# Earlier place for the inverse in a slot, and token gathers two blocks ahead, in a linear-attention and expert-FFN kernel on eight cores

### What does this kernel compute?

```python
# layernorm, then chunked delta-rule attention with 8 heads of 128 features
M = einsum('bhnid,bhnjd->bhnij', wk_beta, wk) * L_mask        # strictly lower triangle
A = solve_triangular(eye + M, eye, lower=True)                # the inverse
v = A @ v;  wk_cumdecay = A @ (wk_beta * dec_exp)
def step(S, inp):                                             # a scan over chunks
    v_new = v_i - wkcd_i @ S
    o_i = rk_i * exp(dec_i) @ S + attn @ v_new
    S_new = S * exp(dec_i[-1]) + (wk_i * dw).T @ v_new
x = x + (xn + (o * gate) @ W_out.T)
# layernorm again, then top-1 routing over 4 experts
top_expert = argmax(xn2 @ Wr + br)
out = relu(xn2 @ We1[e] + be1[e]) @ We2[e] + be2[e]           # e = top_expert of the token
x = x + out
```

### What was edited?

The inverse's steps move into the first half of a slot and use banks 4 and 5; the value products (pe_values), which held these banks, move to the end of the slot, just ahead of the key-state products. Of two masked-product chunks the first is done right after the slot's output, the other at the end. The orders of VectorE and ScalarE follow. In the expert part the token rows and biases of blocks 0 and 1 are gathered at the start, and those of block b+2 between the second-matmul weight gathers of block b; the two scatters of a block are spread over two pieces.

```diff
@@ prog_gpsimd
     for b in range(NB):
-        if b + 1 < NB:
-            if b >= 2:
-                eng.wait_ge(d_y(k, (b + 1) % 3), 32 * ((b - 2) // 3 + 1))
-            eng.wait_ge(k.sem.s_be2, b + 1)
-            if b >= 1:
-                eng.wait_ge(k.sem.s_relu, 32 * b)
-            gather_tokens(nc, eng, k, dr, b + 1, last_token, last_bias)
         for c in range(8):
+            if b > 0 and c < 2:
+                eng.wait_ge(k.sem.s_h1, 32 * b + 4 * c + 2)
+                eng.wait_ge(k.sem.s_y, 4 * b)
+                scatter_rows(nc, eng, k, out_d, b - 1, c, last_token)
...
             if b + 1 < NB:
                 eng.wait_ge(k.sem.s_h1, 32 * b + 4 * c + 4)
...
-            if c == 0 and b > 0:
-                eng.wait_ge(k.sem.s_y, 4 * b)
-                scatter_tokens(nc, eng, k, out_d, b - 1, last_token)
         for c in range(8):
...
+            if b + 2 < NB:
+                if c in (0, 2):
+                    if b >= 1:
+                        eng.wait_ge(d_y(k, (b + 2) % 3), 32 * ((b - 1) // 3 + 1))
+                    gather_rows(nc, eng, k, dr, b + 2, c // 2, last_token)
+                if c == 5:
+                    eng.wait_ge(k.sem.s_relu, 32 * b + 32)
+                    gather_bias1(nc, eng, k, dr, b + 2, last_bias)
+                if c == 7:
+                    eng.wait_ge(k.sem.s_be2, b + 2)
+                    gather_bias2(nc, eng, k, dr, b + 2, last_bias)
@@ prog_tensor, the slot loop
         pe_vnew(nc, eng, k, n)
+        if more:
+            pe_y16(nc, eng, k, m)
         if n in (2, 6):
             pe_gates(nc, eng, k, n // 4 + 2)
         if more:
-            pe_values(nc, eng, k, m)
+            pe_e2(nc, eng, k, m, 0)
+            pe_t16(nc, eng, k, m)
             pe_sup(nc, eng, k, n)
-            pe_e2(nc, eng, k, m, 0)
             pe_e2(nc, eng, k, m, 1)
+            pe_y32(nc, eng, k, m)
         pe_out(nc, eng, k, n)
+        for c in e1_chunks(n)[:1]:
+            pe_e1(nc, eng, k, c)
         if n in (2, 6):
             pe_decay(nc, eng, k, n // 4 + 2)
         if more:
+            pe_t1u1(nc, eng, k, m)
             pe_qb(nc, eng, k, m, 0)
             pe_qb(nc, eng, k, m, 1)
-            pe_y16(nc, eng, k, m)
+            pe_y64(nc, eng, k, m)
         if n > 0:
             pe_x2T(nc, eng, k, n - 1, 0)
-        if more:
-            pe_t16(nc, eng, k, m)
         pe_proj(nc, eng, k, n, 0)
         if more:
-            pe_y32(nc, eng, k, m)
+            pe_u2(nc, eng, k, m)
         pe_proj(nc, eng, k, n, 1)
-        if more:
-            pe_t1u1(nc, eng, k, m)
         if n > 0:
             pe_x2T(nc, eng, k, n - 1, 1)
         if more:
-            pe_y64(nc, eng, k, m)
+            pe_values(nc, eng, k, m)
             pe_ks(nc, eng, k, m)
         if n > 0:
             pe_router(nc, eng, k, n - 1)
-        if more:
-            pe_u2(nc, eng, k, m)
...
-        for c in e1_chunks(n):
+        for c in e1_chunks(n)[1:]:
             pe_e1(nc, eng, k, c)
```

More of the change, by code:

```diff
@@ L419, in prog_gpsimd @@
     last_token, last_weight, last_bias = eng.to_reg(2047), eng.to_reg(4095), eng.to_reg(511)
-    gather_tokens(nc, eng, k, dr, 0, last_token, last_bias)
-    for b in range(NB):
-        if b + 1 < NB:
-            if b >= 2:
-                eng.wait_ge(d_y(k, (b + 1) % 3), 32 * ((b - 2) // 3 + 1))
-            eng.wait_ge(k.sem.s_be2, b + 1)
-            if b >= 1:
-                eng.wait_ge(k.sem.s_relu, 32 * b)
-            gather_tokens(nc, eng, k, dr, b + 1, last_token, last_bias)
-        for c in range(8):
+    for u in range(2):
+        gather_rows(nc, eng, k, dr, 0, u, last_token)
+    gather_bias1(nc, eng, k, dr, 0, last_bias)
+    gather_bias2(nc, eng, k, dr, 0, last_bias)
+    for u in range(2):
+        gather_rows(nc, eng, k, dr, 1, u, last_token)
+    gather_bias1(nc, eng, k, dr, 1, last_bias)
+    for b in range(NB):
+        for c in range(8):
+            if b > 0 and c < 2:
+                eng.wait_ge(k.sem.s_h1, 32 * b + 4 * c + 2)
+                eng.wait_ge(k.sem.s_y, 4 * b)
+                scatter_rows(nc, eng, k, out_d, b - 1, c, last_token)
+            if b == 0 and c == 2:
+                eng.wait_ge(k.sem.s_be2, 1)
+                gather_bias2(nc, eng, k, dr, 1, last_bias)
             if b + 1 < NB:
@@ L442, in prog_gpsimd @@
                                              bounds_check=last_weight, oob_is_err=False).then_inc(d_w2(k, c), 16)
+            if b + 2 < NB:
[9 more added lines that the diff above has]
+                    gather_bias2(nc, eng, k, dr, b + 2, last_bias)
     eng.wait_ge(k.sem.s_y, 4 * NB)
-    scatter_tokens(nc, eng, k, out_d, NB - 1, last_token)
+    for u in range(2):
+        scatter_rows(nc, eng, k, out_d, NB - 1, u, last_token)
     for slot in range(3):
@@ L502, in pool_subst, with gather_rows, gather_bias1, gather_bias2 @@
     nc.gpsimd.memset(k.xs, 0.0).then_inc(k.sem.s_dw, 1)
[L505 to L509, removed]
+def gather_rows(nc, eng, k, dr, b, u, last_token):
+    nc.gpsimd.indirect_dma_start(out=k.x2g(b % 3, u), out_offset=None, in_=dr["x2d"][:],
+                                 in_offset=rows_at(k.slot_u[:, 2 * b + u:2 * b + u + 1]),
+                                 bounds_check=last_token, oob_is_err=False).then_inc(d_xg(k, b % 3), 16)
+def gather_bias1(nc, eng, k, dr, b, last_bias):
     nc.gpsimd.indirect_dma_start(out=k.be1g(b % 2), out_offset=None, in_=dr["be1t"][:], in_offset=rows_at(k.bidx_u[:, b:b + 1]),
                                  bounds_check=last_bias, oob_is_err=False).then_inc(d_be1(k, b % 2), 16)
+def gather_bias2(nc, eng, k, dr, b, last_bias):
     nc.gpsimd.indirect_dma_start(out=k.be2g, out_offset=None, in_=dr["be2t"][:], in_offset=rows_at(k.bidx_u[:, b:b + 1]),
                                  bounds_check=last_bias, oob_is_err=False).then_inc(k.sem.d_be2, 16)
[L516 to L520, removed]
+def scatter_rows(nc, eng, k, out_d, b, u, last_token):
+    nc.gpsimd.indirect_dma_start(out=out_d[:], out_offset=rows_at(k.slot_u[:, 2 * b + u:2 * b + u + 1]),
+                                 in_=k.x2g(b % 3, u, 0, 1024), in_offset=None,
+                                 bounds_check=last_token, oob_is_err=False).then_inc(d_y(k, b % 3), 16)
 def prog_tensor(nc, eng, k):
@@ L557, in prog_tensor @@
     pe_y64(nc, eng, k, 0)
+    pe_u2(nc, eng, k, 0)
+    eng.wait_ge(k.sem.d_ww, 16)
+    pe_values(nc, eng, k, 0)
     pe_ks(nc, eng, k, 0)
-    pe_u2(nc, eng, k, 0)
     pe_rows(nc, eng, k, 1)
@@ L792, in pe_y16 @@
     eng.wait_ge(k.sem.s_ins, n + 1)
-    pe_clear(eng, k, W3)
+    pe_clear(eng, k, 4)
     m, t = hv(k.mnT[n % 6]), k.tb[n % 2].rearrange("p (h q s) -> p h q s", h=8, q=4)
     for h in range(H):
-        mm = nc.tensor.matmul(k.pk[W3][:, h * 64:(h + 1) * 64].rearrange("p (q s) -> p q s", q=4), m[:, h, :], t[:, h, :, 0:16], start=True, stop=True)
+        mm = nc.tensor.matmul(k.pk[4][:, h * 64:(h + 1) * 64].rearrange("p (q s) -> p q s", q=4), m[:, h, :], t[:, h, :, 0:16], start=True, stop=True)
     mm.then_inc(k.sem.s_y16, 1)
-    k.clear[W3] = (k.sem.s_y16v, n + 1)
+    k.clear[4] = (k.sem.s_y16v, n + 1)
 def pe_t16(nc, eng, k, n):
@@ L804, in pe_t16 @@
     u, y = hv(k.ub[n % 2]), k.y16.rearrange("p (h q s) -> p h q s", h=8, q=4)
-    pe_clear(eng, k, B)
+    pe_clear(eng, k, 5)
     for h in range(H):
-        mm = nc.tensor.matmul(k.pk[B][:, h * 64:(h + 1) * 64].rearrange("p (q s) -> p q s", q=4), u[:, h, :], y[:, h, :, 0:16], start=True, stop=True)
+        mm = nc.tensor.matmul(k.pk[5][:, h * 64:(h + 1) * 64].rearrange("p (q s) -> p q s", q=4), u[:, h, :], y[:, h, :, 0:16], start=True, stop=True)
     mm.then_inc(k.sem.s_t16, 1)
-    k.clear[B] = (k.sem.s_t16v, n + 1)
-    pe_clear(eng, k, W3)
+    k.clear[5] = (k.sem.s_t16v, n + 1)
+    pe_clear(eng, k, 4)
     u4 = k.ub[n % 2].rearrange("p (h q s) -> p h q s", h=8, q=4)
     for h in range(H):
-        mm = nc.tensor.matmul(k.pk[W3][:, h * 64:(h + 1) * 64].rearrange("p (q s) -> p q s", q=4), hv(k.y16)[:, h, :], u4[:, h, :, 16:32], start=True, stop=True)
+        mm = nc.tensor.matmul(k.pk[4][:, h * 64:(h + 1) * 64].rearrange("p (q s) -> p q s", q=4), hv(k.y16)[:, h, :], u4[:, h, :, 16:32], start=True, stop=True)
     mm.then_inc(k.sem.s_u16, 1)
-    k.clear[W3] = (k.sem.s_u16v, n + 1)
+    k.clear[4] = (k.sem.s_u16v, n + 1)
 def pe_y32(nc, eng, k, n):
     eng.wait_ge(k.sem.s_t16v, n + 1)
-    pe_clear(eng, k, A)
+    pe_clear(eng, k, 5)
     m, t = hv(k.mnT[n % 6]), k.tb[n % 2].rearrange("p (h a b) -> p h a b", h=8, b=64)
     for h in range(H):
-        mm = nc.tensor.matmul(k.pk[A][:, h * 64:(h + 1) * 64].rearrange("p (a b) -> p a b", b=32), m[:, h, :], t[:, h, :, 0:32], start=True, stop=True)
+        mm = nc.tensor.matmul(k.pk[5][:, h * 64:(h + 1) * 64].rearrange("p (a b) -> p a b", b=32), m[:, h, :], t[:, h, :, 0:32], start=True, stop=True)
     mm.then_inc(k.sem.s_y32, 1)
-    k.clear[A] = (k.sem.s_y32v, n + 1)
+    k.clear[5] = (k.sem.s_y32v, n + 1)
 def pe_t1u1(nc, eng, k, n):
```

(95 more changed lines are left out.)

11 lines of the change are left out of this document (4 added, 7 removed).

### What did one profiled run look like?

One profiled execution on the slowest core, in us unless ns is written; L12 is line 12 of the kernel. 1 busy time (PEld: TensorE's weight loads), 2 busy tenths in 40 slices (PEclk: granted clock), 3 DMA queues, 4 the chain that ended last, 5 costly groups with the idle time before them and its releaser, 6 DMA issues.

```text
span 1350.2 us, 22811 instructions; the slowest of 8 cores (1320.5 to 1350.2 us)
## 1 busy us (share of the span) xinstructions
PE 1063.0 (79%) x8188; PEld 710.6 (53%) x8188; DVE 435.5 (32%) x956; ACT 476.3 (35%) x940; POOL 421.4 (31%) x482
## 2 busy tenths in 40 slices
PE   1645557688787788762999999399979996999995
PEld 1424345455455455451766757175838663766662
DVE  6675746566666554544010110011010101010100
ACT  2226254466555456420413314031405121423220
POOL 3142332227323522103342424042414431342200
PEclk9966877798788888865999999699989997998886
DMA  5641567653990110075710599859958993110000
GB/s 130 125 75 37 77 77 114 92 82 73 120 119 33 49 48 33 32 231 179 231 55 2 127 167 172 167 130 215 184 123 178 205 174 94 48 47 1 1 1 0
DMA packets 49802, 136.65 MB, mean 101 GB/s; under 512 B 23152, under 2 KB 24096, under 8 KB 41504
## 3 DMA queue, kind: packets, MB, share of 16 engines
q0 software_dynamic: 39616, 94.29, 40.3%
q1 hardware_dynamic: 10080, 40.91, 10.0%
HBM read 427.84 MB, written 36.72 MB: 344 GB/s over the span
## 4 chain that ended last, share of the span: by engine, by line
PE 59%; DVE 11%; ACT 9%; issue 7%; DMA 5%; another core or an unknown queue 4%; POOL 2%; DVEq 2%; ACTq 1%; POOLq 0%; SPq 0%
PE pq L911 22%; PE pq L927 21%; PE pq L786 5%; DMA arena<-x2d,slot_u 4%; ACT arena L1576 3%; PE pq L880 2%; ACT arena L1580 2%; DMA x2d<-arena 2%; DVE arena L1059 1%; DVE arena L1209 1%; ACT arena L1551 1%; PE pq L940 1%; DVE arena L1221 1%; DVE arena L1259 1%
## 5 line engine op out<-in xcount | busy, mean ns | idle before, releaser
L927 PE MATMUL pq<-arena 128*128 128x512 bf16 x1408 | 325.0, 393 | 0.0
L911 PE MATMUL pq<-arena 128*128 128x256 bf16 x2816 | 322.1, 279 | 0.9 <-DVE arena L1404 0.9
L1501 ACT ACTIVATE arena<-pq,arena 128x256 bf16<-128x256 f32 x352 | 167.7, 476 | 395.0 <-PE pq L911 394.6
L911 PEld LDWEIGHTS pq<-arena 128*128 128x128 bf16 x2816 | 281.8, 100 | 41.8 <-issue 1.5
L927 PEld LDWEIGHTS pq<-arena 128*128 128x128 bf16 x1408 | 141.0, 101 | 170.9 <-issue 43.3
L1404 DVE COPY arena<-pq 128x1024 bf16<-128x1024 bf16 x22 | 15.2, 692 | 506.8 <-PE pq L940 506.8
L441 POOL DMA_INDIRECT arena<-we2t,widx_u x80 | 79.2, 990 | 263.3 <-PE pq L927 257.8
L433 POOL DMA_INDIRECT arena<-we1t,widx_u x80 | 79.8, 997 | 132.9 <-PE pq L911 125.0
L467 POOL TENSOR_TENSOR arena<-arena 128x1024 bf16<-128x1024 bf16 x16 | 31.6, 1976 | 255.9 <-PE pq L719 239.9
L786 PE MATMUL pq<-arena 128*128 128x512 bf16 x256 | 77.5, 458 | 0.1
L1049 DVE TENSOR_TENSOR arena<-pq,arena 128x512 f32<-128x512 f32 x44 | 27.3, 684 | 141.0 <-PE pq L927 141.0
(11 more groups left out here) (220 smaller groups left out, 1450.5 us busy)
## 6 DMA issues: line engine op xcount, KB each, us to landing
arena<-x SPq DMA_DIRECT2D x29, 512.0 KB, 4.3
x2d<-arena SPq DMA_DIRECT2D x16, 513.0 KB, 5.1
w1b<-we1t POOLq DMA_DIRECT2D x16, 512.0 KB, 16.1
w2b<-we2t POOLq DMA_DIRECT2D x16, 512.0 KB, 20.6
arena<-w1b SPq DMA_DIRECT2D x8, 1024.0 KB, 17.3
arena<-w2b SPq DMA_DIRECT2D x8, 1024.0 KB, 20.9
arena<-wwT POOLq DMA_DIRECT2D x1, 2048.0 KB, 21.0
arena<-woT POOLq DMA_DIRECT2D x1, 2048.0 KB, 17.6
```

What stands on the lines that cost most here:

```text
L911: mm = nc.tensor.matmul(pk[i % 3][:, 0:256], k.w1(c)[:, kc, fi * 128:(fi + 1) * 128], k.xhT(b % 2)[:, kc, :], start=(kc == 0), stop=(kc == ...
L927: mm = nc.tensor.matmul(pk[4 + u * 2 + jh][:, 0:512], k.h1(c * 4 + fs)[:, u * 128:(u + 1) * 128], k.w2(c)[:, fs, jh * 512:(jh + 1) * 512], ...
L1501: s.activation(k.h1(f), k.pk[(b * 32 + f) % 3][:, 0:256], AF.Relu, bias=k.be1g(b % 2)[:, f:f + 1]).then_inc(k.sem.s_relu, 1)
```

### How long did it take before?

| | |
|---|---|
| time, median of 3 | 1348.45 us (1346.84 to 1356.24) |
| the profiled execution | 1352.06 us |
| its span, slowest core (core 1) | 1350.2 us |
| spans of the others | 1320.5 to 1344.8 us |
| mean granted clock, die 0 and die 1 | 0.871 and 0.895 |
| core 1, 150 to 590 us (slots): PE busy, granted clock | 331.41 us, 0.84 |
| core 1, 640 to 1190 us (blocks): PE busy, granted clock | 504.05 us, 0.96 |
| core 1, 1190 to 1330 us (last blocks): PE busy, granted clock | 140.00 us, 0.83 |
| PE idle in 640 to 1190 us, cores 0 to 7 | 44.9, 46.0, 50.7, 52.1, 32.1, 40.4, 42.2, 41.8 us |

### Faster or slower?

Change in run time: -4.5%.

The kernel after takes 1291.22 us (median of 10 runs) against 1348.46 us before; the ratio is 0.9551 with a 95% interval of 0.9519 to 0.9584, so 57 us are gone by the medians and 60 by the ratio. Two of the ten runs of the kernel after (1384.87 and 1398.77 us) and one of the kernel before (1464.81 us) took much longer, at a lower granted clock on one die in the two runs of the kernel after, and the ratio leaves such runs out. The forecast was 1301 us in a range of 1272 to 1328.

A forecast was written before the change was run, and what follows sets the result against it. The prediction took TensorE, not always fed, to bound both changed parts. From 1348 us it took 32 for the expert part and 20 for the slots and added 5 for clock: about 1301 us, range 1272 to 1328.

The forecast's parts named there:

- Tokens no longer wait behind weights: Expert part, core 1: tokens gathered two blocks ahead no longer wait behind weight gathers; 35 of 51 us go.
- the leftover of the first two: Expert part, core 1: wait for second-matmul weights remaining in blocks from 808.64 and about 946; some 10 us, then none.
- The other cores idle as much, so they gain the same way: Expert part: the other cores idle 32 to 52 us in the same stretch, so the slowest core gains about 32.
- Slots, 20 us: Slots: TensorE waits less on the inverse's chain and state update; 1 to 1.5 us a slot, 20 with regained clock.
- The feared 4 us a slot more: Slot front: short chain without value products waits 4 us more on VectorE and ScalarE, 60 in all; kernel about 1385.
- clock that fewer gaps bring back: Slots: fewer TensorE gaps bring back clock, counted within the 20 us slot gain.
- The clock, 5 us lost: Last blocks of core 1, already at 0.83 clock: TensorE with fewer pauses may fall there sooner, costing 5 us.

### Why was the prediction right, and which steps were not?

**The main cause.** Most of the gain is in the expert part. With the new gather order alone the kernel took 0.9687 of the time before (0.9621 to 0.9752), with the slot order alone 0.9899 (0.982 to 0.9978); together they measured 0.9551. The gather order works in two ways. It puts the token rows of block b+2 among the weight transfers of block b and not behind them, and it ends a run of eight or nine indirect transfers that GpSimd issued back to back at every block's start. On four cores of a chip ScalarE got TensorE's signals only every 2.97 us during such a run, for groups that TensorE had finished 0.87 us apart, and TensorE stood still for want of an emptied bank. With the issues only spaced out, the blocks of these four cores took 679.4 us and not 699.3; with the tokens moved ahead as well, 666.5.

**Tokens no longer wait behind weights: right, its size nearly so.** The prediction held that of 51 us of token waits on the slowest core about 35 would go and the rest turn into waits for weights. The three blocks with a new expert fell from 220.9 to 191.2 us on that core, 29.7 less, and its only wait left in the blocks was for second-matmul weights, 17.1 us. Two terms were off. Of the 60.4 us that this core waited for tokens in all, 14.4 fell before the first block, not 9, and 45.9 in the blocks. And the split was off: it priced the leftover of the first two at 10 and 0 us, and the three blocks were 5.7, 6.4 and 9.6 us above an ordinary one.

**"The other cores idle as much, so they gain the same way": the amount was near by luck, the reason wrong.** TensorE stood idle 32 to 52 us on every core in that stretch, and the prediction took all of it for token waits. On cores 4 to 7 nearly none of it was (0 to 9.7 us a core). There the first matmul of each ordinary block took 34.7 us where 28.0 would do, some 7 us a block, part idle and part slower clock after the idle. This was to be seen before, had the waits of one of these cores been listed: core 5 of the kernel before has

```profile
PE pq L911 <- ACT arena L1501: 30.6, 18, 2.0
PE pq L911 <- issue: 16.1, 10, 2.7
```

28 short waits for ScalarE's copies or for nothing that the profile shows, and no long one, while core 1 in the same stretch (from 640 us on) has only

```profile
PE pq L940 <- ACT arena L1637: 45.9, 3, 22.1
```

which is the wait for tokens. When only the issues were spaced out, with the tokens still behind the weights, the first matmul fell to 28.2 us and the blocks from 699.3 to 679.4 us on the four cores that show the late signals. When four issues that move no data were added to the kernel after, it rose to 36.1 us and the blocks took 710.6 us, against 28.9 and 666.5 with the same gather order and without them. Traffic and queue order are thus not needed for it; the issuing is enough. Which part of the issuing delays the signals, and why only four of the eight cores show it, was not settled. The token waits had been hidden there: with the spacing alone they came out, 46.5 us in three waits. That the longer blocks had given the queue time is the likely reason and was not tested by itself.

**Slots, 20 us: right in size on the mean core, not in where it comes from.** The first block started 19.7 us earlier (616.1 against 635.8 on the mean core; 14.2 on the core that now ends last), and with the slot order alone at 617.7, against 638.1 and 638.4 in two kernels run beside it that kept the old slots. Of two other parts of the new slot order neither carries most of it: with ScalarE's and VectorE's statistics of the last four tiles put back from the middle of slots 1 and 3 to the ends of slots 0 and 2, slots 1 and 3 grew by 0.7 and 0.6 us and the first block came 4.0 us later, with both masked-product chunks at the end again it came 3.7 us earlier. What is left is the inverse's new place, with the value products and ScalarE's copies that moved with it. That is by elimination; the inverse was not moved back alone, and what the statistics carry, nothing to some 8 us, stays open. The forecast had slots 1 to 1.5 us shorter each and named no loss ahead of them; they were 1.87 us shorter on the mean, but 13 of the 28 us came from slots 1 and 3 and 19 from the last five, with nothing from the rest, and 8.3 us were lost in front of the first slot and behind the last. Most of the waiting moved and did not vanish: between 150 and 520 us of core 1 the inverse's steps waited 31.0 us before and 17.3 after, the state update 28.4 and 0, but the router's product 0.2 and 20.9 and the masked products 3.4 and 17.6. The feared 4 us a slot more in the short chain at the slot's front did not come. The forecast also counted on clock that fewer gaps bring back, and none came back that can be seen (next step).

**The clock, 5 us lost: this did not happen.** The prediction feared that a TensorE with fewer pauses would sooner fall to the clock that core 1 showed at the end. That core's last two blocks had taken 134.8 us; after the change they took 111.9 at full clock. The change did not bring these 23 us, however. The low clock was a steady 0.81 that cores 0 and 1 were granted from 1201 us to the end of this one execution, and cores 2 and 3 for 175 us between 90 and 375 us; none of the profiles of the kernel after and its variants shows it on any core. TensorE was busy throughout the last blocks of core 1 (124.00 us of 124), before the fall and in it. What set that clock no run shows, and for the forecast it was chance: nothing was lost there, and nothing was won by the change.

In the slots the mean clock went from 0.842 to 0.864 while TensorE's idle time on the mean core fell from 110.4 to 96.9 us (between the first and the last product of new values). That is no gain of the change either, as the low mean of before is that of cores 2 and 3 (0.804 and 0.789), which idled least of all; the other six went from 0.857 to 0.862. In two kernels on one chip, old slots with the new gathers and new slots with the old gathers, the clock was 0.860 and 0.859 while the idle time fell from 113.5 to 97.6 us. The Trainium skill says in "TensorE: Matmul & The Clock Gate", in its part on the clock gate, that TensorE falls to the lower of its two levels, 1.2 GHz, when it has been idle. Core 5 of the kernel before agrees with it: after the pauses at a block's start (2.35 us busy in 7) its mean clock was 0.70 for the next 9 us. The last blocks of cores 0 and 1 do not, with 0.81 and no pause.

**The sum.** Forecast 1348 - 32 - 20 + 5, about 1301; measured 1291.2. On core 7, which now ends last, the first block starts 14.2 us earlier, the blocks are 39.1 us shorter (694.7 to 655.6) and 3.2 us less follow the last matmul: 56.5 in all. Against the forecast the slots gave 6 us less there and the blocks 7 more, the 5 us of clock were not lost, and the 3 us at the end had not been counted. The sum came within 10 us because these errors partly cancel, and because the blocks of cores that never waited long for tokens gained about as much as the token waits of core 1 had promised.

**Where the rest of the loss sits.** On core 7, the slowest after, a block with a new expert has an 11 us gap in its first matmul. Its timeline:

```profile
845.77 1.55 POOL L520 DMA_INDIRECT arena<-x2d,slot_u  x1 [18.26 <-DMA out<-arena,slot_u]
...
852.80 0.47 ACT L1528 ACTIVATE arena<-pq,arena 128x256 bf16<-128x256 f32 x1 [27.66 <-PE pq L929]
...
857.68 0.99 POOL L443 DMA_INDIRECT arena<-we2t,widx_u  x1 [0.27 <-issue]
858.94 0.99 POOL L531 DMA_INDIRECT arena<-be2t,bidx_u  x1 [0.27 <-issue]
863.76 1.20 ACT L1528 ACTIVATE arena<-pq,arena 128x256 bf16<-128x256 f32 x3 [10.49 <-remote]
```

GpSimd waited 18.3 us for the scatter of the block before to land, because the gather two blocks ahead reuses its rows; the issues that had piled up then left one after another until 860 us, and ScalarE's next signal came at 863.8, 3.8 us after the last of them had ended. The new order thus makes a run of its own where the expert changes. That these issues cause the gap is inferred from the runs with spaced and with added issues; a kernel without this wait was not run.

### What carries over to other kernels?

List the waits of a core of each die before pricing a change: equal idle time on two cores can have two causes, and here the slowest core told only one. An indirect transfer costs more than its place in a queue: a run of them issued back to back can hold up TensorE's signals, here on four of eight cores, so space them between pieces of work. Gather what is small and soon needed ahead of what is large, and then expect the large one to be the next wait.

### What did the runs show of the hardware that was not expected?

While GpSimd issued indirect transfers back to back, at about 1.0 us each with 0.27 us between, TensorE's signals on four cores reached ScalarE late, 2.97 us apart where the groups were 0.87 us apart; in the longest case ScalarE stood idle for 10.5 us beside finished groups. GpSimd too got them late: on core 5 its issue at 702.90 us waited for a group whose last matmul had ended at 697.8. ScalarE's own signals to TensorE were not late: TensorE restarted 0.15 us after ScalarE's activation ended (696.64 to 696.79). It was cores 4 to 7 in the profiles of before and after, and cores 0 to 3 in all six experiments, on two chips; the other four cores, with the same program, had first matmuls of 28.0 us throughout.

An indirect transfer whose indexes all lie beyond the table kept GpSimd as long as a real one, 1.01 against 1.00 us. The Trainium skill says in "Perfetto Trace Analysis", section "Per-instruction lifecycle", that the time shown for a transfer issued by GpSimd ends when its descriptors are written and not when the data has moved. The trace agrees: the token gather before took 1.00 us as an instruction and landed after 46.17 us.
